# Attention with a gated feed-forward: the second diagonal item is added by VectorE

## The chip, the cores and the metric

The kernel runs on one core of one Trainium2 chip. The metric is the device time of one execution in microseconds; less is better. Five engines work side by side, each through its own queue of instructions in order: TensorE (PE in the profile, PEld for its weight loads), VectorE (DVE), ScalarE (ACT), GpSimd (POOL) and SyncE (SP, which issues the DMAs here). They meet at semaphores.

## The reference

x has two batches of 2048 tokens, 512 wide. From xn, the normalised x, two branches are computed, and the output is x + s * g.

```python
s = attention(xn)        # layer norm with ln_g, ln_b; 16 heads of 32; causal; softmax; Wo, bo
g = silu(ffn(xn))        # ternary w_fc (1280 wide), relu, square, ternary w_proj
return x + s * g
```

In the attention, A = softmax(QK^T / sqrt(32)) with the keys after a query masked out, and the result of a head is A V. The kernel computes exp of the scores without dividing, sums exp(...) over the keys (the denominators), and divides the weighted values by them. The change touches the sum over the keys alone.

## The kernel before

Two blocks follow each other. The front block normalises x, projects Q, K and V and prepares the weights; it ends near 360 us. The attention block, `attend_block` (L913), holds everything else, and the change lies in it.

**Quads, groups, items.** The 32 heads of both batches are taken as 8 quads of four heads. In a quad, the 2048 queries are four groups of 512 columns; g says how far along the sequence a group is, k counts all 32 groups. Quads 0 to 6 take g = 0, 1, 2, 3, the last quad 3, 2, 1, 0 (`ORDER`, L53). Keys come in tiles of 128. `attention_items` (L56) cuts a group into items, one for each step n of the block: 4g items of one key tile ahead of the diagonal, with 512 query columns; then the diagonal as three items: the first key tile with all 512 columns; the second with the 384 columns from 128 on ("the diagonal's second item", n - 1 when n is the group's last item); and the third and fourth tile together, with 256 and 128 columns. That is 3, 7, 11 and 15 items for g = 0 to 3, 288 in all. For each item ScalarE writes exp of the scores of four heads into w32, a ring of six slots of 4 x 512 float32 columns (`weights`, L1258).

**The sum over the keys.** An item contributes to the denominators in one of two ways. GpSimd adds an item's four heads elementwise to the sum acc (`add`, L1329), for the items whose key tile is below `summed_keys(g)` (L893): none for g = 0, key tiles 1 to 4 for g = 1, 1 to 8 for g = 2 and 1 to 10 for g = 3 (the first addition takes items 0 and 1 together). The rest goes to TensorE: at the end of the group, `denominators` (L1149) multiplies a matrix of ones with acc (L1159) and with every item that GpSimd left (L1163), all into one PSUM bank. These products are float32 with 128 rows and 32 columns of weights for each of the four heads, so four heads write the four quarters of the bank; one product of the program is two instructions in the trace. VectorE copies the bank to den (`take_sums`, L1402) and takes the reciprocals in four parts (L1413); GpSimd multiplies (L1350) and writes the two halves of the result (L1354).

**Three banks in turn.** The bank of the denominators is one of three, mx_ps. They serve in strict turns: rounds of scores for the row maxima (`maxima`, L1115, its matmul is L107), the transposed maxima (`transpose_maxima`, "rows", L1125), the sums (L1149) and the output projection (L1167). `bank_turns` (L873) numbers the turns. Turn e on TensorE waits until VectorE has taken turn e - 3 (`turn`, L1085); VectorE takes a round with a reduction (`reduce`, L1379: L117, or L115 at the diagonal, where a second short instruction reads the accumulator).

**The order in a step.** Each engine's queue is written out step by step. A step of TensorE has: the scores of item n + 2, first half; round part 0; feed-forward, first half; round part 1; the rows' turn, if one is due; feed-forward, second half; round part 2; the scores' second half; round part 3; `weighted(n)` (L1131, matmul L1145); at the end of a group `denominators(n)`; round part 4. A part has no round, one or two. VectorE goes through the same five parts: the reductions of part 0, then of part 1, then the rows (L1397, L1399) and in two steps of 18 the gate (L1433), then parts 2 and 3; in part 4 first reciprocals and the copy of the sums, then the reductions. GpSimd in a step has an addition if one is due, the feed-forward's `square_tail` (L1345), and at set steps `normalise`, `output_tail` and `gated` (L1359, L1361).

**Who waits for the sums.** The first addition of a group on GpSimd waits for the sums of the group before (L1334), as acc is read by them. ScalarE reuses a slot of w32 six items later, and waits for the item's weighted values, and for the addition that read it or, for what TensorE sums, for the sums (L1263 to L1268).

Of the kernel before, what the change touches and what calls it, by code (L numbers as in the profile page):

```python
# [28 lines left out]
P = 128  # L29
B, S, D = 2, 2048, 512  # L30
H, DH = 16, 32
# [5 lines left out]
G = 512  # L37
JT = G // P
# [11 lines left out]
HQ = 4  # L50
# [16 lines left out]
ITEMS = attention_items()  # L67
# [721 lines left out]
W_RING = 6  # L789
# [14 lines left out]
def rounds_by(n):  # L804

    spans, at = divmod(n + 1, SPAN)
    return min(NR, PRE + 7 * (n + LAG + 1), LEAD + sum(ROUNDS_IN) * spans + sum(ROUNDS_IN[:at]))


def rounds_at(n, part):  # L810

    if n >= N:
        return range(0)
    a, b = (rounds_by(n - 1) if n > -LAG else PRE), rounds_by(n)
    if n == -LAG:
        return range(a, b if part == 0 else a)
    if b - a <= PARTS:
        return range(a + part, min(b, a + part + 1))
    return range(a + (b - a) * part // PARTS, a + (b - a) * (part + 1) // PARTS)
# [9 lines left out]
GROUP_END = {LAST[k]: k for k in range(GROUPS_Q)}  # L829
# [60 lines left out]
TURN = bank_turns()  # L890


def summed_keys(g):  # L893

    return JT * g + (0, 1, 1, -1)[g]
# [14 lines left out]
ADDED = sums_after()  # L910


def attend_block(nc, x, qk_dram, v_dram, xf_dram, gate_dram, o_dram, out, kept):  # L913
# [3 lines left out]
    with ExitStack() as ctx:  # L917
# [3 lines left out]
        def sem(name):  # L921
            return ctx.enter_context(nc.semaphore(name))
# [3 lines left out]
        w32 = sb("w32", [P, W_RING, HQ, G], F32)  # L926
        acc = sb("acc", [P, HQ, G], F32)
        ones = sb("ones_dh", [P, DH], F32)
# [30 lines left out]
        s_set = sem("s_set")  # L959
        s_st, s_exp = sem("s_st"), sem("s_exp")  # L960
        s_av, s_oc = sem("s_av"), sem("s_oc")
        s_add = sem("s_add")
        s_turn, s_taken = sem("s_turn"), sem("s_taken")
        s_mm, s_mh = sem("s_mm"), sem("s_mh")
        s_rec = sem("s_rec")
# [5 lines left out]
        with nc.Block() as block:  # L971
# [112 lines left out]
            def _(pe):  # L1084
# [64 lines left out]
                def denominators(n):  # L1149

                    k, g, _, _ = ITEMS[n]
                    if g:
                        pe.wait_ge(s_add, ADDED[n])
                    if k == 0:
                        pe.wait_ge(s_set, 1)
                    bank = turn(("sums", k))
                    if g:
                        for h in range(HQ):
                            nc.tensor.matmul(bank[DH * h:DH * (h + 1)], ones[:], acc[:, h], start=True, stop=False, skip_group_check=True)  # L1159
                    for m in range(n - 2 - (JT * g - summed_keys(g)), n + 1):  # L1160
                        for key, q0, at in ITEMS[m][2]:
                            for h in range(HQ):
                                last = nc.tensor.matmul(bank[DH * h:DH * (h + 1), q0:G], ones[:], w32[:, m % W_RING, h, at:at + G - q0],  # L1163
                                                        start=(key == 0), stop=(key == JT * g + JT - 1), skip_group_check=True)
                    last.then_inc(s_turn, 1)

                def project_out(i):  # L1167
# [88 lines left out]
            @block.scalar  # L1256
            def _(act):
                def weights(n, half):  # L1258

                    cols = ITEMS[n][3]  # L1260
                    if half == 0 and n >= W_RING:
                        old = n - W_RING
                        k, g, parts, _ = ITEMS[old]  # L1263
                        act.wait_ge(s_av, old + 1)
                        if parts[0][0] < summed_keys(g):
                            act.wait_ge(s_add, ADDED[old])
                        else:
                            act.wait_ge(s_turn, TURN["sums", k] + 1)  # L1268
                    for h in (2 * half, 2 * half + 1):
                        act.wait_ge(s_st, HQ * n + h + 1)  # L1270
                        nc.scalar.activation(w32[:, n % W_RING, h, 0:cols], st_ps[:, (HQ * n + h) % 3, 0:cols], ACT.Exp,  # L1271
                                             scale=SCALE).then_inc(s_exp, 1)

                def copy_out(n):
                    k = GROUP_END[n]
                    act.wait_ge(s_av, n + 1)
                    if k >= 2:
                        act.wait_ge(s_ol, k - 1)
                    nc.scalar.activation(o32[:, k % 2], o_ps[:], ACT.Copy).then_inc(s_oc, 1)

                def output_head(k):
                    act.wait_ge(s_on, k + 1)
                    if k >= GROUPS_Q - NG + 2:
                        act.wait_ge(s_turn, TURN["out", JT * (k - (GROUPS_Q - 2 * NG) - 1) - 1] + 1)
                    elif k >= 2:
                        act.wait_ge(st_o[k % 2], 16 * (k // 2))
                    nc.scalar.activation(o_hl[:, k % 2, 0], o32[:, k % 2], ACT.Copy).then_inc(s_oh, 1)

                def relu(a, m):
                    act.wait_ge(s_f1, HT * a + m + 1)  # L1290
                    nc.scalar.activation(r32[:, m % 2], ff_ps[:, 0:FT], ACT.Relu, scale=0.25).then_inc(s_re, 1)  # L1291

                def square(a, m):
                    act.wait_ge(s_re, HT * a + m + 1)
                    if HT * a + m >= 2:
                        act.wait_ge(s_sl, HT * a + m - 1)
                    nc.scalar.activation(q32[:, m % 2], r32[:, m % 2], ACT.Square).then_inc(s_sq, 1)
                    if m == 0 and a:
                        act.wait_ge(s_f2, 2 * a)
                    nc.scalar.activation(s_hd[:, m], r32[:, m % 2], ACT.Square).then_inc(s_sh, 1)  # L1300

                def gate_tanh(a, t):
                    act.wait_ge(s_f2, 2 * a + t + 1)
                    if a:
                        act.wait_ge(st_g[t], 16 * a)
                    nc.scalar.activation(g32[:, t], ff_ps[:], ACT.Tanh, scale=kept["ffn_scale"][:]).then_inc(s_e, 1)

                for n in range(-LAG, N + TAIL):
                    a, at = divmod(n, SPAN)
                    if n - 1 in GROUP_END:  # L1310
                        copy_out(n - 1)
                    if 0 <= n < N and at in (13, 17):
                        gate_tanh(a, (at - 13) // 4)
                    if n + LAG < N:
                        weights(n + LAG, 0)
                    if 0 <= n < N and at < HT:
                        relu(a, at)
                    if n + LAG < N:
                        weights(n + LAG, 1)
                    if 0 <= n < N and at < HT:  # L1320
                        square(a, at)
                    if n in HEAD_AT:
                        output_head(HEAD_AT[n])
# [54 lines left out]
            def _(dve):  # L1378
# [11 lines left out]
                def split_rows(k):  # L1390
                    e = TURN["rows", k]
                    dve.wait_ge(s_turn, e + 1)
                    if k >= 4:
# [5 lines left out]
                    nc.vector.scalar_tensor_tensor(m_rows[:, k % 2, 1], rows, -1.0 / 256, m_rows[:, k % 2, 0],  # L1399
                                                   ALU.mult, ALU.subtract).then_inc(s_taken, 1)  # L1400

                def take_sums(k):  # L1402
                    e = TURN["sums", k]
                    dve.wait_ge(s_turn, e + 1)
                    if k >= 2:
                        dve.wait_ge(s_on, k - 1)
                    nc.vector.tensor_copy(den[:, k % 2], mx_ps[:, e % 3]).then_inc(s_taken, 1)
# [27 lines left out]
                for n in range(-LAG, N + TAIL):  # L1435
                    for part in range(PARTS):
                        if part == 4:
                            for slot in (3, 2, 1, 0):
                                if n - 1 - slot in GROUP_END and GROUP_END[n - 1 - slot] < GROUPS_Q - NG:
                                    reciprocal(GROUP_END[n - 1 - slot], slot)  # L1440
                            if n - 1 in GROUP_END and GROUP_END[n - 1] >= GROUPS_Q - NG:
                                for slot in range(4):
                                    reciprocal(GROUP_END[n - 1], slot)
                            if n in GROUP_END:
                                take_sums(GROUP_END[n])
                        for r in rounds_at(n, part):
                            reduce(r)
                        if part == 1:
                            if n - 1 in MAXIMA_END:
                                split_rows(MAXIMA_END[n - 1])  # L1450
                            if 0 <= n < N and n % SPAN in (13, 17):
                                gate(n // SPAN, (n % SPAN - 13) // 4)
                        if part == 4 and n in OUT_AT:
                            biased(OUT_AT[n])
                    if n in MAXIMA_END:
                        join_maxima(MAXIMA_END[n])
# [48 lines left out]
```

## Time and profile before

| what | value |
|---|---|
| median of 3 runs | 1658.87 us (1657.68 to 1658.91) |
| the profiled execution | 1656.52 us |
| its span, from first to last instruction | 1654.7 us |
| granted TensorE clock, mean of the span | 0.986 of full speed |
| TensorE busy | 1590.4 us (96%) |
| VectorE busy | 1118.1 us (68%) |
| ScalarE busy | 939.3 us (57%) |
| GpSimd busy | 1135.0 us (69%) |

The profiled execution is one run of the program; its own time stands beside its span, and about 1.8 us lie outside the span. Busy time of TensorE is the time in which at least one matmul is under way, from a record whose ends are modelled; matmuls overlap, so the distance between the starts of two of them says more than their lengths. A row of a group of instructions has the line, the engine, the operation, what is written and read with its shape, the count, the busy time of all together and the mean of one, and the engine's idle time just before them with what ended it.

### The profile page before, as it was taken

What the parts mean: (1) busy time and instruction counts of PE and PEld (TensorE: products, weight loads), DVE (VectorE), ACT (ScalarE), POOL (GpSimd) and SP (SyncE); (2) the same over time, 40 slices, a digit from 0 to 9 for tenths busy, and PEclk for the clock granted to TensorE, in tenths of its full rate; (3) what the DMA queues carried; (4) which work ended last, traced back from release to release, by engine and by line L of the source; (5) the groups of instructions that cost most, each with busy time, mean ns of one, the idle gap of its engine ahead of it and who ended that gap; (6) DMA issues with size and microseconds to landing.
All of it is one profiled execution on the core that took longest, in us unless ns stands there. A gap on an engine that the chain in (4) does not pass through costs nothing.

```text
span 1654.7 us, 28807 instructions
## 1 busy us (share of the span) xinstructions
PE 1590.4 (96%) x10801; PEld 736.2 (44%) x10801; DVE 1118.1 (68%) x2457; ACT 939.3 (57%) x1941; POOL 1135.0 (69%) x587
## 2 busy tenths in 40 slices
PE   6899998989999999999999999999999999998987
PEld 4545554534444443544444444444444434343433
DVE  6574545559877877877687777767776777675016
ACT  4355342326575776667576766656675656564641
POOL 2223334106994999499689949895989599797962
PEclk9999999989999999999999999999999999999999
DMA  5454453451013101310311032124213312212135
GB/s 200 159 167 174 140 178 106 123 166 28 33 30 103 36 30 39 78 42 27 105 37 37 19 98 93 62 68 113 80 43 93 104 64 68 82 35 65 52 115 191
DMA packets 118594, 143.96 MB, mean 87 GB/s; under 512 B 8612, under 2 KB 84408, under 8 KB 118456
## 3 DMA queue, kind: packets, MB, share of 16 engines
q1 hardware_dynamic: 118456, 142.12, 27.7%
q8 instruction: 86, 1.41, 0.4%
q14 instruction: 52, 0.43, 0.1%
HBM read 84.16 MB, written 57.67 MB: 86 GB/s over the span
## 4 chain that ended last, share of the span: by engine, by line
PE 57%; POOL 16%; DVE 2%; issue 2%; DMA 1%; ACT 0%; SPq 0%; POOLq 0%; ACTq 0%; DVEq 0%
POOL acc L1339 14%; PE o_ps L1145 12%; PE mx_ps L107 12%; PE st_ps L1109 11%; PE ff_ps L1210 7%; PE ff_ps L1194 6%; PE mx_ps L1163 4%; PE mx_ps L1179 3%; PE st_ps L1112 2%; PE mx_ps L1159 1%; DVE mx L117 1%; POOL s_tl L1345 1%; POOL o L1350 1%; DMA gt<-gate 1%; POOL y L1359 0%
## 5 line engine op out<-in xcount | busy, mean ns | idle before, releaser
L1271 ACT ACTIVATE w<-st_ps 128x512 f32<-128x512 f32 (+1 forms) x1152 | 596.0, 571 | 376.5 <-PE st_ps L1109 205.7
L1339 POOL TENSOR_TENSOR acc<-acc,w 128x2048 f32<-128x2048 f32 x152 | 688.9, 4532 | 6.2
L117 DVE TENSOR_REDUCE mx<-mx_ps 128x1 f32<-128x512 f32 x752 | 502.6, 685 | 132.3 <-PE mx_ps L107 124.3
L107 PE MATMUL mx_ps<-kb,qc 96*128 96x512 f16 (+2 forms) x1232 | 423.0, 353 | 6.2 <-PEq L258 5.2
L1109 PE MATMUL st_ps<-qc,kb 98*128 98x512 f16 (+3 forms) x1280 | 355.8, 351 | 15.6 <-ACT w L1271 15.4
L1145 PE MATMUL o_ps<-w,vq 128*32 128x512 f32 (+3 forms) x2560 | 294.1, 541 | 0.0
L115 DVE CUSTOM_DVE_ANT_0 mx_ps<-mx_ps,mask_qk 128x128 f32<-128x128 f32 x480 | 235.7, 495 | 56.6 <-PE mx_ps L107 53.9
L1345 POOL TENSOR_TENSOR s_tl<-q,s_hd 128x256 f16<-128x256 f32 x160 | 107.1, 673 | 166.2 <-ACT s_hd L1300 166.1
L107 PEld LDWEIGHTS mx_ps<-kb,qc 96*128 96x128 f16 x1232 | 117.7, 97 | 216.3 <-DVE mx L117 68.3
L1109 PEld LDWEIGHTS st_ps<-qc,kb 98*128 98x128 f16 x1280 | 118.5, 99 | 169.3 <-ACT w L1271 99.5
L1194 PE MATMUL ff_ps<-xf,fc_T 128*128 128x256 f16 x1280 | 189.7, 273 | 0.0
L1194 PEld LDWEIGHTS ff_ps<-xf,fc_T 128*128 128x128 f16 x1280 | 123.3, 98 | 54.5 <-issue 0.5
L392 POOL TENSOR_SCALAR qk_head<-qk 128x512 f16<-128x512 f32 x64 | 46.0, 724 | 136.6 <-ACT qk L455 127.1
L1339 POOL TENSOR_TENSOR acc<-w 128x2048 f32<-128x2048 f32 x24 | 108.7, 4530 | 42.4 <-PE mx_ps L1163 31.8
L1210 PE MATMUL ff_ps<-proj_T,s_hd 128*128 128x512 f16 x320 | 121.4, 379 | 5.1 <-POOL s_tl L1345 5.0
L1210 PE MATMUL ff_ps<-proj_T,s_tl 128*128 128x512 f16 x320 | 121.1, 378 | 0.0
L455 ACT ACTIVATE qk<-pjs,qk_bias,unscale 128x512 f32<-128x512 f32 x64 | 49.6, 777 | 124.6 <-PE pjs L751 122.3
L1413 DVE RECIPROCAL den<-den 128x128 f32<-128x128 f32 x128 | 118.5, 937 | 0.0
L547 DVE TENSOR_TENSOR qk_tail<-qk,qk_head 128x512 f16<-128x512 f32 x64 | 47.1, 740 | 89.7 <-POOL qk_head L392 89.6
L1145 PEld LDWEIGHTS o_ps<-w,vq 128*32 128x32 f32 x2560 | 53.8, 108 | 102.8 <-issue 84.9
L1112 PE MATMUL st_ps<-mask_kq,identb 128*128 128x128 bf16 x512 | 97.5, 222 | 0.0
L1291 ACT ACTIVATE r<-ff_ps 128x256 f32<-128x256 f32 x160 | 61.5, 384 | 57.1 <-PE ff_ps L1194 56.9
(145 smaller groups left out, 1830.0 us busy)
## 6 DMA issues: line engine op xcount, KB each, us to landing
xin<-in_L_attn_X SPq DMA_DIRECT2D x8, 1024.0 KB, 7.0
qk_split<-qk_head SPq DMA_DIRECT2D x64, 128.0 KB
qk_split<-qk_tail SPq DMA_DIRECT2D x64, 128.0 KB
v_split<-v SPq DMA_DIRECT2D x32, 256.0 KB, 4.1
qc<-qk_split SPq DMA_DIRECT2D x32, 256.0 KB, 3.9
vq<-v_split SPq DMA_DIRECT2D x16, 512.0 KB, 5.0
xf<-xf_split SPq DMA_DIRECT2D x16, 512.0 KB, 3.8
gate<-g SPq DMA_DIRECT2D x32, 256.0 KB, 2.1
```

What stands on the lines that cost most here:

```text
L107: return nc.tensor.matmul(bank[:, 0:w], q[0:96, h, i * P:(i + 1) * P], k[0:96, h, 0:w], start=True, stop=True)
L115: return nc.vector.tensor_tensor_reduce(bank[:, 0:w], bank[:, 0:w], kept["mask_qk"][:, G - w:G], 1.0, -BIG, ALU.add, ALU.max, mx[:, k % 2, ...
L117: return nc.vector.tensor_reduce(mx[:, k % 2, c, JT * h + i:JT * h + i + 1], bank[:, 0:w], AX.X, ALU.max)
L1109: last = nc.tensor.matmul(to, kb[0:98, u % 2, h, key * P:(key + 1) * P], qc[0:98, k % Q_RING, h, q0:G], start=True, stop=not diagonal)
L1112: last = nc.tensor.matmul(to[:, 0:P], kept["identb"][:], kept["mask_kq"][:], start=False, stop=True)
L1145: last = nc.tensor.matmul(o_ps[d, q0:G], vq[:, key, d], w32[:, n % W_RING, h, at:at + G - q0], start=(key == 0), stop=(key == JT * g + JT ...
L1194: last = nc.tensor.matmul(ff_ps[:, 0:FT], kept["fc_T"][:, k, m * P:(m + 1) * P], xf[:, t, k], start=(k == 0 and t == 0), stop=(k == KT - 1 ...
L1210: last = nc.tensor.matmul(ff_ps[:], w[:, m, t * P:(t + 1) * P], kept["proj_T"][:, m], start=(m == 0 and w is s_hd), stop=(m == HT - 1 and ...
L1271: nc.scalar.activation(w32[:, n % W_RING, h, 0:cols], st_ps[:, (HQ * n + h) % 3, 0:cols], ACT.Exp, scale=SCALE).then_inc(s_exp, 1)
L1339: nc.gpsimd.tensor_tensor(acc[:], first[:], w32[:, n % W_RING], ALU.add).then_inc(s_add, 1)
L1345: nc.gpsimd.tensor_tensor(s_tl[:, m], q32[:, m % 2], s_hd[:, m], ALU.subtract).then_inc(s_sl, 1)
L1413: nc.vector.reciprocal(den[:, k % 2, c], den[:, k % 2, c]).then_inc(s_rec, 1)
```

## The change

VectorE gets one addition per group, `add_second`. It adds the diagonal's second item (384 columns of four heads) to columns 128 to 511 of acc; for g = 0, where there was no acc, it writes the sum of the first two diagonal items into these columns. It stands in VectorE's queue in the group's last step, part 1, ahead of that part's reductions. It waits for the item's exponentials and, for g > 0, for GpSimd's last addition of the group; for g = 0 for the sums of the group before. `denominators` waits for it instead of GpSimd, and leaves out the product of the second item; for g = 0 it multiplies acc's 384 columns and the first 128 columns of the first item in place of 512 and 384 columns. ScalarE waits for it before it reuses the second item's slot.

```diff
-                    if g:
-                        pe.wait_ge(s_add, ADDED[n])
+                    pe.wait_ge(s_second, k + 1)
...
+                    for h in range(HQ):
+                        d = slice(DH * h, DH * (h + 1))
+                        if g:
+                            nc.tensor.matmul(bank[d], ones[:], acc[:, h], start=True, stop=False, skip_group_check=True)
+                        else:
+                            nc.tensor.matmul(bank[d, P:G], ones[:], acc[:, h, P:G], start=True, stop=False, skip_group_check=True)
+                    if g == 0:
                         for h in range(HQ):
-                            nc.tensor.matmul(bank[DH * h:DH * (h + 1)], ones[:], acc[:, h], start=True, stop=False, skip_group_check=True)
-                    for m in range(n - 2 - (JT * g - summed_keys(g)), n + 1):
+                            nc.tensor.matmul(bank[DH * h:DH * (h + 1), 0:P], ones[:], w32[:, (n - 2) % W_RING, h, 0:P],
+                                             start=False, stop=False, skip_group_check=True)
+                    for m in list(range(n - 2 - (JT * g - summed_keys(g)), n - 1) if g == 3 else ()) + [n]:
...
                             act.wait_ge(s_add, ADDED[old])
+                        elif parts[0][0] == JT * g + 1:
+                            act.wait_ge(s_second, k + 1)
...
+                def add_second(n):
+
+                    k, g, _, _ = ITEMS[n]
+                    dve.wait_ge(s_exp, HQ * n + HQ)
+                    if g:
+                        dve.wait_ge(s_add, ADDED[n])
+                        first = acc
+                    else:
+                        if k:
+                            dve.wait_ge(s_turn, TURN["sums", k - 1] + 1)
+                        first = w32[:, (n - 1) % W_RING]
+                    nc.vector.tensor_tensor(acc[:, :, P:G], first[:, :, P:G], w32[:, n % W_RING, :, 0:G - P], ALU.add).then_inc(s_second, 1)
...
+                        if part == 1 and n in GROUP_END:
+                            add_second(n - 1)
                         for r in rounds_at(n, part):
                             reduce(r)
```

## Rows read from the trace of the kernel before

**Rows 1.** The page: TensorE's busy time, and the chain that ended last.
```profile
PE 1590.4 (96%) x10801; PEld 736.2 (44%) x10801; DVE 1118.1 (68%) x2457; ACT 939.3 (57%) x1941; POOL 1135.0 (69%) x587
...
PE 57%; POOL 16%; DVE 2%; issue 2%; DMA 1%; ACT 0%; SPq 0%; POOLq 0%; ACTq 0%; DVEq 0%
```

**Rows 2.** One stretch: busy us of each engine, clock, DMA share, GB/s.
```profile
675.00:820.00 145.00, 143.94 (x1056) 63.62 (x1057) 112.90 (x258) 99.15 (x214) 121.36 (x50) 1.00 0.16 47
```

**Rows 3.** The waits: us in total, times, longest.
```profile
DVE den L1407 <- PE mx_ps L1163: 80.3, 32, 8.4
...
POOL acc L1339 <- PE mx_ps L1163: 31.8, 21, 10.5
```

**Rows 4.** Timeline, end of a group 2: start, us, engine, line, [idle before].
```profile
749.19 4.53 POOL L1339 TENSOR_TENSOR acc<-acc,w 128x2048 f32<-128x2048 f32 x1
...
753.68 1.16 POOL L1354 TENSOR_TENSOR o_hl<-o,o_hl 128x512 f16<-128x512 f32 x1
...
754.02 0.14 DVE L115 DVE_READ_ACCUMULATOR2_ANT mx<- 128x1 f32 x1
...
754.33 0.69 DVE L117 TENSOR_REDUCE mx<-mx_ps 128x1 f32<-128x512 f32 x1 [0.17 <-PE mx_ps L107]
...
754.79 1.30 POOL L1345 TENSOR_TENSOR s_tl<-q,s_hd 128x256 f16<-128x256 f32 x2
...
755.27 0.38 PE L107 MATMUL mx_ps<-kb,qc 96*128 96x512 f16 x1
...
756.26 1.04 PE L1159 MATMUL mx_ps<-acc,ones_dh 128*32 128x512 f32 x8
...
757.12 1.48 PE L1163 MATMUL mx_ps<-w,ones_dh 128*32 128x384 f32 x24
...
758.66 0.69 DVE L1407 COPY den<-mx_ps 128x512 f32<-128x512 f32 x1 [2.07 <-PE mx_ps L1163]
```

**Rows 5.** Grouped lines, shapes apart: busy us, mean ns, idle before.
```profile
L117 DVE TENSOR_REDUCE mx<-mx_ps 128x1 f32<-128x512 f32 x752 | 502.6, 685 | 132.3 <-PE mx_ps L107 124.3
...
L1163 PE MATMUL mx_ps<-w,ones_dh 128*32 128x384 f32 x256 | 26.5, 486 | 0.0
...
L505 DVE TENSOR_REDUCE amax<-qc 128x1 f32<-128x2048 f32 x3 | 6.8, 2277 | 0.0
...
L1428 DVE TENSOR_TENSOR y<-y,xt 128x512 f32<-128x512 f32 x8 | 5.5, 692 | 0.3
```

**Rows 6.** Timeline, end of a group 3: two reductions, then the sums.
```profile
815.68 1.29 DVE L117 TENSOR_REDUCE mx<-mx_ps 128x1 f32<-128x512 f32 x2 [0.31 <-PE mx_ps L107]
...
817.02 1.04 PE L1159 MATMUL mx_ps<-acc,ones_dh 128*32 128x512 f32 x8
```

**Rows 7.** Timeline, end of the kernel: VectorE beside GpSimd.
```profile
1632.82 1.27 POOL L1350 TENSOR_TENSOR o<-o,den 128x512 f32<-128x512 f32 x1 [9.85 <-DVE den L1413]
...
1633.34 1.29 DVE L1426 TENSOR_TENSOR y<-y,gt 128x512 f32<-128x512 f32 x1
```

**Rows 8.** Timeline, end of a group 0.
```profile
829.33 0.67 POOL L1345 TENSOR_TENSOR s_tl<-q,s_hd 128x256 f16<-128x256 f32 x1 [3.55 <-ACT s_hd L1300]
...
829.72 0.14 DVE L115 DVE_READ_ACCUMULATOR2_ANT mx<- 128x1 f32 x1
...
832.01 2.34 PE L1163 MATMUL mx_ps<-w,ones_dh 128*32 128x512 f32 x32
```

**Rows 9.** Timeline, end of a group 1.
```profile
709.60 0.69 DVE L117 TENSOR_REDUCE mx<-mx_ps 128x1 f32<-128x512 f32 x1 [0.85 <-PE mx_ps L107]
709.75 1.18 POOL L1354 TENSOR_TENSOR o_hl<-o,o_hl 128x512 f16<-128x512 f32 x1
710.21 0.29 DVE L115 CUSTOM_DVE_ANT_0 mx_ps<-mx_ps,mask_qk 128x128 f32<-128x128 f32 x1
710.86 0.69 POOL L1345 TENSOR_TENSOR s_tl<-q,s_hd 128x256 f16<-128x256 f32 x1
...
711.97 1.04 PE L1159 MATMUL mx_ps<-acc,ones_dh 128*32 128x512 f32 x8
```

More of the change, by code:

```diff
@@ L961, in attend_block @@
         s_av, s_oc = sem("s_av"), sem("s_oc")
-        s_add = sem("s_add")
+        s_add, s_second = sem("s_add"), sem("s_second")
         s_turn, s_taken = sem("s_turn"), sem("s_taken")
@@ L1156, in denominators @@
                     bank = turn(("sums", k))
-                    if g:
+                    for h in range(HQ):
[5 more added lines that the diff above has]
+                    if g == 0:
                         for h in range(HQ):
-                            nc.tensor.matmul(bank[DH * h:DH * (h + 1)], ones[:], acc[:, h], start=True, stop=False, skip_group_check=True)
-                    for m in range(n - 2 - (JT * g - summed_keys(g)), n + 1):
+                            nc.tensor.matmul(bank[DH * h:DH * (h + 1), 0:P], ones[:], w32[:, (n - 2) % W_RING, h, 0:P],
+                                             start=False, stop=False, skip_group_check=True)
+                    for m in list(range(n - 2 - (JT * g - summed_keys(g)), n - 1) if g == 3 else ()) + [n]:
                         for key, q0, at in ITEMS[m][2]:
@@ L1163, in denominators @@
                                 last = nc.tensor.matmul(bank[DH * h:DH * (h + 1), q0:G], ones[:], w32[:, m % W_RING, h, at:at + G - q0],
-                                                        start=(key == 0), stop=(key == JT * g + JT - 1), skip_group_check=True)
+                                                        start=False, stop=(key == JT * g + JT - 1), skip_group_check=True)
                     last.then_inc(s_turn, 1)
```

## The prediction, written before the result was known

> **What bounds the kernel now.** I read the engine table and the chain that ended last, then a stretch by itself, the waits, the grouped lines, and last the timeline around group ends. TensorE is busy 96% of the span and stands on 57% of the chain that ended last; GpSimd is on 16% of it [rows 1]. In the stretch from 675 to 820 us, one round through four groups, it is busy 143.9 of 145 us at the full granted clock, VectorE 112.9 and GpSimd 121.4 [rows 2]. What is taken out of TensorE's stream, or put into it as a wait, should reach the end. GpSimd's chains do not break this: of the 24 first additions of a group, 21 are released by the products of the sums before [rows 3]. A GpSimd-bound group thus begins when TensorE ends the last one, and hands a shift on.
>
> VectorE looks free at this very place: before each of the 32 copies of the denominators it waits for TensorE, 80.3 us in all [rows 3], 2.5 us each. That could cover added work on VectorE. The order of its queue decides whether it does, and I judge that it mostly doesn't.
>
> **What goes.** Every group end loses the product of 384 columns of four heads (group 0: 512 + 384 columns become 384 + 128, the same difference). The 512-column product of four heads takes 757.12 - 756.26 = 0.86 us of stream [rows 4]; 384 columns are 0.64 us. The mean of one instruction, 486 ns [rows 5], is of no use: four heads run beside each other. 32 x 0.64 = 20.6 us, all on TensorE's path.
>
> **What comes.** One VectorE addition per group, 128 x 1536 float32, both inputs in SBUF. The trace has this operation at 512 elements: 692 ns. The reductions give the slope: 685 ns for 512 and 2277 for 2048 elements, 1.04 ns each [rows 5]. So 0.692 + 1024 x 0.00104 = 1.75 us; the bounds are those rows themselves, 0.69 and 2.28 (at the first no end would be held by more than the saving; at the second each of 27 ends below would cost 0.5 more, 14 us in all), and I take 1.75, near the middle of the slope, which these rows give for the same engine and type. 32 x 1.75 = 56 us more on VectorE, which has idle time for it in total, but not at the right moment.
>
> **Where it stands.** The addition is queued in the last step of a group after the reduction of the first round of scores (r0) and ahead of those of r1, r2, r3. Behind it wait these reductions, and for them TensorE: three banks take turns, so a turn may start only when the turn three before it has been taken. A step has some 3.7 us on TensorE; its last matmul before the sums and the sums themselves depend on r1 or r0. I work one of each kind with two handoffs: VectorE's instructions in a row advance 0.60 us for one of 0.69 (two in 1.29, [rows 6]), and from VectorE's end to the matmul released by it I take 0.15 us, an estimate: rather more than twice the 0.06 us between the end of the sums (758.60) and VectorE's copy (758.66, [rows 4]).
>
> *Group 2 (six ends with a turn for the maxima's rows between r1 and r2).* r0 is reduced at 754.16; GpSimd's last addition was over at 753.72 [rows 4]. So the addition may begin at 754.1. But GpSimd works on o_hl from 753.68 to 754.84. What happens then is seen at the end of the trace: VectorE's y times gt, also two SBUF inputs, began at 1633.34 under a GpSimd operation that ended at 1634.09, and took 1.29 us, 0.75 of waiting and 0.54 of work, against 0.69 alone [rows 7, 5]. So it starts when GpSimd's ends and saves 0.15 of its length: 754.84 + 1.75 - 0.15 = 756.44. r1's reduction ends 757.05. Matmul r3 (755.27 before) needs r1's bank: 757.20, 1.93 later. The sums follow at 758.19 and last 0.64 less: net +1.29 us. Six: +7.7.
>
> *Group 0 (six ends, the same order of turns).* r0 is reduced at 829.86, GpSimd ends at 830.00 [rows 8], the addition at 831.6, r1 at 832.2. Matmul r3 stands as far before the sums (832.01) as in group 2 (0.99), at 831.02, and comes at 832.35: +1.33 - 0.64 = +0.69. Six: +4.1.
>
> *Group 1 (six, no rows' turn).* r0 is reduced at 710.29; GpSimd's o_hl lasts to 710.93; the addition ends at 712.53. r1 is 128 wide and done at 712.88; the sums take over r1's bank and start at 713.03 for 711.97 [rows 9]: +1.06 - 0.64 = +0.42. Six: +2.5.
>
> *Group 3 (seven).* r0 is reduced at 816.37, GpSimd is idle, the addition ends at 818.05; the sums wait for it until 818.20 for 817.02 [rows 6]: +1.18 - 0.64 = +0.54. Seven: +3.8.
>
> *The rest.* The first two ends, with seven rounds in the step, like group 0: +1.4. One end of group 2 without a rows' turn: about -0.1. The last four have no or early rounds, the addition is under TensorE's own work and all of the saving stays: -2.6.
>
> Sum: 7.7 + 4.1 + 2.5 + 3.8 + 1.4 - 0.1 - 2.6 = +16.8 us. After the sums VectorE was idle before and is idle still (2.07 us before the copy at 758.66 became about 1), so the lag ends there and nothing grows from end to end. The waits on ScalarE's side cost nothing: the slot of the added item is free earlier than before, and it is asked for three steps later.
>
> The profiled execution took 1656.5 us; 1656.5 + 16.8 = 1673.3. The median of the runs is 2.35 us above it, so the forecast is 1675.7, rounded to 1676.
>
> The Trainium skill has the rule behind the long y times gt (SBUF, State Buffer; Who interferes with whom): a VectorE instruction with two SBUF inputs contends with a GpSimd instruction that reads SBUF, and whichever comes second is blocked for the whole of the other. By that rule this addition meets GpSimd at each end of groups 1 and 2; the 1.29 for 0.69 us agrees. A chip without it is the second rival.
>
> **The rivals.**
> - *The addition is hidden* (faster). If r1's bank or the sum isn't what TensorE waits for, or if TensorE's stream has gaps after it that absorb 1 to 2 us per end, only the saving shows: 1658.9 - 20.6 = 1638. For it: the 80.3 us of VectorE's idle time, and that by GpSimd's last addition (753.72) there are 2.5 us to the sums. Against it: the idle time lies behind the reductions that the addition holds up. The point from which it decides: r1 must be reduced by 755.12, 0.15 before matmul r3, and the addition alone would end at 755.85.
> - *No contention.* Then group 2 has the addition at 755.85, r1 at 756.46, r3 at 756.61: +0.70; group 1 has r1 at 712.35, sums at 712.5: -0.1. Sum 4.2 + 4.1 - 0.8 + 3.8 + 1.4 - 0.1 - 2.6 = +10.0: 1669. For it: the two long ones of the trace are few.
> - *The addition waits for GpSimd's whole queue.* In group 2 two s_tl follow directly, to 756.09: addition at 757.69, r3 at 758.45, net +2.54; in group 1 s_tl to 711.55, net +1.04. Sum +28: 1687. Against it nothing but the one case of [rows 7], where VectorE got in after one operation, with none queued behind it.
> - *Half of the delay is absorbed.* After a hold ScalarE and GpSimd have caught up, and the GpSimd-bound stretches late in groups 3 may give back some. About +8: 1667. Against it: the additions of a group start only at the sums' end.
>
> **Chances.** Forecast (1671 to 1681) 0.45; no contention, or something between, 0.17; half absorbed 0.10; whole queue 0.10; hidden 0.13; no net effect, where saving and delay cancel, 0.05. A measurement of this kernel tells 0.2% (3.3 us) from no change. From the cases: slower 0.82 (the first four), same 0.05, faster 0.13. The range is 1661 to 1686: its top takes in a longer addition (half of the way to 2.28 us adds some 7 us over 27 ends), its low end the absorbed case with no contention. The likeliest case's own range is 1671 to 1681.
>
> **What would show it.** In the changed profile: the addition 32 times, 1.75 us alone and about 2.4 as recorded at the ends of groups 1 and 2; the matmuls of the scores' rounds waiting for VectorE in the last step; in group 3 the products of acc released by the addition; VectorE's wait for the sums down from 80.3 us to between 25 and 45; the stretch 675 to 820 longer by some 3 us. Wrong: if the step's matmuls before the sums keep their distances, or if the time from one sums' end to the next shrinks by 0.64.

## The result and the profile after

The change makes the kernel slower: 1676.55 us in the median of four runs (1672.78 to 1679.59) for 1658.89, ratio 1.0113 with a 95% interval of 1.0093 to 1.0134. The profiled execution took 1676.37 us, 19.85 more than the profiled one of before.

The page of the kernel after, its engines and its chain, to be held against [rows 1]:

```profile
PE 1577.1 (94%) x10609; PEld 730.3 (44%) x10609; DVE 1179.2 (70%) x2489; ACT 940.2 (56%) x1941; POOL 1153.7 (69%) x587
...
PE 45%; POOL 21%; DVE 7%; issue 5%; DMA 1%; ACT 0%; SPq 0%; POOLq 0%; DVEq 0%; ACTq 0%
```

TensorE has 192 matmuls fewer and is busy 13 us less, while the span is 20 us longer: the time lies in waits, not in work. On the chain that ended last VectorE's share went from 2% to 7%, though VectorE is no fuller than 70%, and GpSimd's from 16% to 21%.

The grouped lines of the kernel after (count, then busy us and mean ns), the addition in its two forms:

```profile
L1421 DVE TENSOR_TENSOR acc<-acc,w 128x1536 f32<-128x1536 f32 x24 | 52.3, 2177 | 3.2 <-POOL acc L1347 3.2
...
L1421 DVE TENSOR_TENSOR acc<-w 128x1536 f32<-128x1536 f32 x8 | 15.1, 1888 | 0.0
```

Undisturbed it takes 1.75 us, as the row in group 3 below shows; the means are longer. One row of the waits of the kernel before, which the rows ahead of the prediction don't have, and the waits of the kernel after (us in total, times, longest):

```profile
PEld mx_ps L107 <- DVE mx L117: 68.3, 96, 0.8
```

```profile
PEld mx_ps L107 <- DVE mx L117: 92.0, 109, 2.2
...
POOL acc L1347 <- PE mx_ps L1169: 44.3, 20, 10.8
DVE den L1428 <- PE mx_ps L1169: 41.6, 32, 2.9
...
PE mx_ps L107 <- DVE mx L117: 17.7, 16, 1.7
PEld mx_ps L1159 <- DVE acc L1421: 17.2, 13, 1.7
```

VectorE's wait for the sums fell from 80.3 us [rows 3] to 41.6: it does use the time. The price is in the first row and the last two: TensorE's weight loads wait longer for reductions, up to 2.2 us at once where it was 0.8, and TensorE now waits for reductions ahead of a round's matmul, and ahead of acc's products for the addition. The last two were not among the larger waits before.

The timeline of one end of group 2, to be held against [rows 4]:

```profile
606.91 1.16 POOL L1362 TENSOR_TENSOR o_hl<-o,o_hl 128x512 f16<-128x512 f32 x1
...
607.26 2.42 DVE L1421 TENSOR_TENSOR acc<-acc,w 128x1536 f32<-128x1536 f32 x1
...
608.02 2.81 POOL L1353 TENSOR_TENSOR s_tl<-q,s_hd 128x256 f16<-128x256 f32 x2
...
609.60 0.68 DVE L117 TENSOR_REDUCE mx<-mx_ps 128x1 f32<-128x512 f32 x1
...
610.34 0.39 PE L107 MATMUL mx_ps<-kb,qc 96*128 96x512 f16 x1 [1.66 <-DVE mx L117]
...
611.33 1.04 PE L1159 MATMUL mx_ps<-acc,ones_dh 128*32 128x512 f32 x8
612.19 0.83 PE L1169 MATMUL mx_ps<-w,ones_dh 128*32 128x256 f32 x16
612.95 0.39 PE L107 MATMUL mx_ps<-kb,qc 96*128 96x512 f16 x1
```

It reads as a chain: GpSimd's o_hl runs to 608.07, the addition begun at 607.26 lasts to 609.68, the reduction of r1 to 610.28, and matmul r3 starts 0.06 us later after 1.66 us of nothing. The two s_tl of GpSimd take 2.81 us here, 1.30 before [rows 4]: they are held by the addition in their turn.

The other three kinds of end, in the same timeline, groups 1, 3 and 0 in this order:

```profile
713.56 1.19 POOL L1362 TENSOR_TENSOR o_hl<-o,o_hl 128x512 f16<-128x512 f32 x1
...
714.03 2.97 DVE L1421 TENSOR_TENSOR acc<-acc,w 128x1536 f32<-128x1536 f32 x1
...
714.67 0.70 POOL L1353 TENSOR_TENSOR s_tl<-q,s_hd 128x256 f16<-128x256 f32 x1
...
717.41 1.06 PE L1159 MATMUL mx_ps<-acc,ones_dh 128*32 128x512 f32 x8 [1.43 <-DVE mx L115]
...
823.95 1.75 DVE L1421 TENSOR_TENSOR acc<-acc,w 128x1536 f32<-128x1536 f32 x1
...
825.75 1.07 PE L1159 MATMUL mx_ps<-acc,ones_dh 128*32 128x512 f32 x8 [0.89 <-DVE acc L1421]
...
837.91 1.81 DVE L1421 TENSOR_TENSOR acc<-w 128x1536 f32<-128x1536 f32 x1
...
840.38 0.39 PE L107 MATMUL mx_ps<-kb,qc 96*128 96x512 f16 x1 [1.08 <-DVE mx L117]
```

In group 1 the addition outlasts o_hl and the s_tl behind it; in group 3 nothing is in its way and acc's products wait for it alone; in group 0 it is again the bank of r1.

Not every end of a group has the same neighbours. In group 2 at k = 22 GpSimd is idle, and the addition takes its bare 1.75 us:

```profile
1234.45 1.75 DVE L1421 TENSOR_TENSOR acc<-acc,w 128x1536 f32<-128x1536 f32 x1
...
1237.27 0.67 POOL L1353 TENSOR_TENSOR s_tl<-q,s_hd 128x256 f16<-128x256 f32 x1 [3.83 <-ACT s_hd L1308]
```

**An account by ends.** The copy of the denominators stands once at each end. The distance from one copy to the next, minus the same distance in the kernel before, gives what each end costs or wins. I worked these out from the starts of the 32 copies in each trace. All are in us, and a minus is a gain; k are the group's numbers, and * marks an end with a stretch at TensorE's lower clock.

| ends | predicted | after | no addition | one input | addition alone | acc last | later | both |
|---|---|---|---|---|---|---|---|---|
| group 0, k = 8 | +0.69 | +0.61 | -0.64 | +0.47 | +1.26 | +0.62 | +0.45 | +0.45 |
| group 1, k = 9 | +0.42 | +0.98 | -0.65 | -0.25 | +1.63 | +0.91 | +0.46 | -0.88 |
| group 1, k = 21 | +0.42 | +0.30 | -0.65 | -0.24 | +0.94 | +0.25 | -0.19 | -0.93 |
| group 2, k = 6 | +1.29 | +1.19 | -0.65 | +0.52 | +1.88 | +1.21 | +0.36 | -0.29 |
| group 2, k = 10 | +1.29 | +2.85* | -0.65 | +0.53 | +3.55* | +1.18 | +0.36 | -0.29 |
| group 3, k = 11 | +0.54 | +0.45 | -0.66 | +0.44 | +1.10 | -0.65 | +1.62 | -0.67 |
| last quad, k = 29 | -0.64 | -0.62 | -0.63 | -0.62 | +0.02 | -0.61 | -0.64 | -0.63 |

### The profile page after: what moved, and what is told of

Its sections match the earlier page's. It is cut to its first block, busy times and chain, and to the rows that moved or that the text cites. A ratio compares the mean times of both kernels' runs of the same rounds, so it can differ in the third digit from the quotient of the medians.

```text
span 1674.6 us, 28493 instructions
## 1 busy us (share of the span) xinstructions
PE 1577.1 (94%) x10609; PEld 730.3 (44%) x10609; DVE 1179.2 (70%) x2489; ACT 940.2 (56%) x1941; POOL 1153.7 (69%) x587
## 4 chain that ended last, share of the span: by engine, by line
PE 45%; POOL 21%; DVE 7%; issue 5%; DMA 1%; ACT 0%; SPq 0%; POOLq 0%; DVEq 0%; ACTq 0%
POOL acc L1347 17%; PE o_ps L1145 10%; PE mx_ps L107 9%; PE st_ps L1109 8%; PE ff_ps L1216 6%; PE ff_ps L1200 3%; DVE mx L117 3%; PE mx_ps L1185 2%; PE mx_ps L1169 2%; PE st_ps L1112 2%; DVE acc L1421 2%; PE mx_ps L1159 1%; DVE den L1434 1%; POOL s_tl L1353 1%; POOL y L1367 1%
## 5 line engine op out<-in xcount | busy, mean ns | idle before, releaser
L117 DVE TENSOR_REDUCE mx<-mx_ps 128x1 f32<-128x512 f32 x752 | 502.7, 685 | 129.2 <-PE mx_ps L107 121.3
L107 PE MATMUL mx_ps<-kb,qc 96*128 96x512 f16 (+2 forms) x1232 | 423.1, 353 | 24.4 <-DVE mx L117 17.7
L1353 POOL TENSOR_TENSOR s_tl<-q,s_hd 128x256 f16<-128x256 f32 x160 | 119.7, 752 | 160.0 <-ACT s_hd L1308 160.0
L1441 DVE SCALAR_TENSOR_TENSOR y<-mx_ps,out_scale,out_bias 128x512 f32<-128x512 f32 x32 | 23.9, 747 | 99.2 <-PE mx_ps L1185 99.2
```

The lines of the kernel that those rows point to most:

```text
L107: return nc.tensor.matmul(bank[:, 0:w], q[0:96, h, i * P:(i + 1) * P], k[0:96, h, 0:w], start=True, stop=True)
L117: return nc.vector.tensor_reduce(mx[:, k % 2, c, JT * h + i:JT * h + i + 1], bank[:, 0:w], AX.X, ALU.max)
L1353: nc.gpsimd.tensor_tensor(s_tl[:, m], q32[:, m % 2], s_hd[:, m], ALU.subtract).then_inc(s_sl, 1)
```

## The experiments

**No addition.** Is the saving on the path, and are the holds the addition's?

```diff
-                    nc.vector.tensor_tensor(acc[:, :, P:G], first[:, :, P:G], w32[:, n % W_RING, :, 0:G - P], ALU.add).then_inc(s_second, 1)
+                    if k == 0:
+                        nc.vector.tensor_tensor(acc[:, :, P:G], first[:, :, P:G], w32[:, n % W_RING, :, 0:G - P], ALU.add).then_inc(s_second, 1)
+                    else:
+                        nc.vector.tensor_copy(spare[:, 0:1], w32[:, n % W_RING, 0, 0:1]).then_inc(s_second, 1)
```

> The addition is left out at 31 of the 32 ends (a copy of one element stands in its place, with the same waits), so the sums lack the diagonal's second item; VectorE's copy of the sums is a maximum with 1 instead, which keeps the reciprocals finite. Everything else is as in the changed kernel. My theory: nothing holds TensorE at the ends, and the whole of 32 x 0.64 us shows: 1638 us (1636 to 1641). Rival (products of 384 columns are beside the path, the change's loss is extra work elsewhere): within 4 us of 1659.

Measured: 1639.49 us, where the kernel before took 1657.36 beside it, ratio 0.9893 (0.9878 to 0.9908). Of the 30 ends from k = 2 on, 28 win 0.61 to 0.66 us each. At these ends the products' 0.64 us are fully on TensorE's path, and all that the change costs beyond them, some 37 us (1676.55 - 1639.49), belongs to the addition.

**Addition alone.** The same sum from the other side.

```diff
-                    for m in list(range(n - 2 - (JT * g - summed_keys(g)), n - 1) if g == 3 else ()) + [n]:
+                    for m in range(n - 2 - (JT * g - summed_keys(g)), n + 1):
```

(and for group 0 the products of before. This kernel is the one of before with the addition put in; ScalarE waits for the slot of the second item as before the change.)

> The addition stays with its waits, but TensorE multiplies all items as before the change, so that the second item counts twice in groups 1 to 3 and the addition is unused in group 0. My theory: the holds are the same as in the changed kernel and the products come on top, 32 x 0.64 us: 1697 us (1693 to 1701). Rival (the hold and the products overlap, TensorE has slack at the ends): 1677 to 1685.

Measured: 1698.65 us, ratio 1.0247 (1.0231 to 1.0263). From k = 2 on, 25 of the 30 ends are 0.63 to 0.70 us longer than in the changed kernel, from +0.45 to +1.10 in group 3 for instance. The others have a reason that the trace shows for three of them: at k = 13 and 17 the addition took 2.30 us in place of 2.97, and at k = 14 TensorE kept its full clock, so that this end is 0.68 us shorter. Hold and products add up; they don't cover each other.

**One input.** What part of the holds is waiting for GpSimd?

```diff
-                    nc.vector.tensor_tensor(acc[:, :, P:G], first[:, :, P:G], w32[:, n % W_RING, :, 0:G - P], ALU.add).then_inc(s_second, 1)
...
+                    else:
+                        nc.vector.tensor_reduce(spare[:], w32[:, n % W_RING, :, 0:G - P], AX.X, ALU.max).then_inc(s_second, 1)
```

> In place of the addition VectorE reduces the second item's 4 x 384 columns (one SBUF input, 1.7 us), at 31 of 32 ends; the sums lack the second item, and the copy is a maximum with 1. My theory: the holds of the banks stay, what goes is the waiting for GpSimd, 0.6 to 1.2 us at each end of groups 1 and 2: 1666 to 1669 us. Rival (contention costs nothing, the recorded 2.4 us are overlap): 1675 to 1678. Rival (contention is all of the cost): below 1645.

Measured: 1663.04 us, ratio 1.0039 (1.0024 to 1.0054): below my interval by 3 us. The grouped lines of this kernel:

```profile
L1425 DVE TENSOR_REDUCE spare<-w 128x4 f32<-128x1536 f32 x31 | 54.1, 1746 | 3.2 <-POOL acc L1348 3.2
```

With one SBUF input the instruction takes 1746 ns on average over all 31 ends, beside the same GpSimd operations that stretch the addition to 2177. Group 1 falls from +0.98 to -0.25, group 2 from +1.19 to +0.52, group 3 with an idle GpSimd keeps its +0.44. So there are two costs, and this run separates them: the place in the queue, which still eats the whole saving here, and the contention with GpSimd, which the ends put at some 11 us. The reduction also writes 4 columns where the addition writes 1536, so this run doesn't tell whether the second input or the output is what contends. The 3 us that I missed match in size the two stretches at the lower clock (below), which this kernel doesn't have; no run shows that they are the same 3 us.

**Acc last.** Is TensorE held by the bank or by the sum?

```diff
-                    pe.wait_ge(s_second, k + 1)
...
                         for key, q0, at in ITEMS[m][2]:
                             for h in range(HQ):
+                                nc.tensor.matmul(bank[DH * h:DH * (h + 1), q0:G], ones[:], w32[:, m % W_RING, h, at:at + G - q0],
+                                                 start=first, stop=False, skip_group_check=True)
+                            first = False
+                    pe.wait_ge(s_second, k + 1)
+                    for h in range(HQ):
+                        d = slice(DH * h, DH * (h + 1))
+                        if g:
+                            last = nc.tensor.matmul(bank[d], ones[:], acc[:, h], start=False, stop=True, skip_group_check=True)
```

> Only the order of the products in the sums is changed: the items first, acc last, and the wait for the addition right ahead of acc's products. The addition stays ahead of part 1's reductions. My theory: at the ends of groups 0, 1 and 2 TensorE is held by the bank of round r1, not by the sum, so nothing is won there; at the seven ends of group 3 the addition is ready before the other products are through and 1.2 us are won each: 1668 us (1666 to 1671). Rival (the wait for the addition is what holds all ends): 1645 to 1655.

Measured: 1668.19 us, ratio 1.0066 (1.0049 to 1.0084), as my theory had it and far from the rival. Groups 0, 1 and 2 stay at +0.62, +0.91 and +1.21; group 3 turns from +0.45 to -0.65, and its seven ends win 7.9 us together for 8.4 forecast. The two stretches at the lower clock are missing as well (k = 10 has +1.18 for +2.85), some 3 us that the theory had not counted; what it had right is the ends, and the total within its interval is in part luck. An end of group 3 in the timeline of this kernel:

```profile
822.87 1.75 DVE L1424 TENSOR_TENSOR acc<-acc,w 128x1536 f32<-128x1536 f32 x1
...
823.60 2.55 PE L1164 MATMUL mx_ps<-w,ones_dh 128*32 128x512 f32 x32
825.96 1.04 PE L1171 MATMUL mx_ps<-acc,ones_dh 128*32 128x512 f32 x8
```

The addition ends at 824.62, and its products are needed at 825.96 only. Here the sum was the hold; in the other groups it was the bank.

**Later.** Is it enough to move the addition?

```diff
-                        if part == 1 and n in GROUP_END:
+                        if part == 2 and n in GROUP_END:
                             add_second(n - 1)
```

> Only the addition's place in VectorE's queue is changed: behind part 1's reductions, rows and gate, ahead of part 2's. The order of the products (acc first) and all waits stay. My theory: r1's bank no longer holds TensorE, but the sums now wait for a later addition: at group 3 it ends 2.2 us after the old start of the sums (+1.7 us net each), at group 2 some 1.5 (+1.0), at group 0 about 1.0 (+0.5), at group 1 0.5 to 1.2 (0 to +0.7); 1679 us (1674 to 1684). Rival (only the banks hold TensorE, the later place frees it): 1645 to 1655.

Measured: 1685.54 us, ratio 1.0180 (1.0161 to 1.0199), slower than the change itself and 1.5 us above my interval. The timeline of an end of group 3 in this kernel, the addition and the first product of the sums:

```profile
825.95 1.75 DVE L1421 TENSOR_TENSOR acc<-acc,w 128x1536 f32<-128x1536 f32 x1
...
827.75 1.07 PE L1159 MATMUL mx_ps<-acc,ones_dh 128*32 128x512 f32 x8 [2.08 <-DVE acc L1421]
```

The hold of the sum grew from 0.89 to 2.08 us, +1.62 net, as forecast (1.7). At three of the seven ends of group 3 (k = 7, 15, 23) it is +3.1 to +3.3, with TensorE at its lower clock, and group 3 costs 16.8 us in place of 11.9. The last four ends cost 3.6 us more, for which I had no term. Group 2 cost +0.36 an end and not +1.0, which takes some 4 us off again. The theory is borne out at the ends of group 3 that kept the clock (+1.6, +1.6, +1.5 at k = 3, 11 and 27, and +2.3 at k = 19) and in group 0 (+0.45 for +0.5), but not by the total.

**Both.** Both edits at once.

> Both at once: the addition ahead of part 2's reductions, and the products of the items first, those of acc last. My theory: neither the bank nor the sum holds TensorE for long; group 3 -0.64 us an end, group 1 -0.3, group 2 +0.3, group 0 +0.4 (VectorE is late with the copy and the reciprocals), the last four -0.6: 1653 us (1650 to 1657), a little faster than before the change. Rival (56 us more work on VectorE cost time wherever they stand): 1662 or more.

Measured: 1648.74 us for 1656.35, ratio 0.9965 (0.9951 to 0.9979): faster than before the change, and 1 us better than my interval. At the ends group 0 costs 0.45 us, groups 1, 2 and 3 win 0.88, 0.29 and 0.65 at most of theirs, and in the last quad k = 30 and 31 cost 1.29 and 0.99. The waits of this kernel:

```profile
PEld mx_ps L107 <- DVE mx L117: 76.3, 116, 0.8
...
DVE den L1431 <- PE mx_ps L1171: 13.2, 11, 2.5
```

No wait of a round's weights for the reduction of L117 is longer than 0.8 us, as before the change, and VectorE waits 13.2 us at 11 ends for the sums, for 41.6 at 32. Most of the 56 us of additions is thus covered: what decides is that neither a reduction nor a product which TensorE needs soon stands behind the addition. The cover isn't complete: group 2 wins 0.29 of its 0.64 us, and group 0 still costs 0.45 us an end. The group 1 after it wins 0.88, 0.24 more than the products are worth, so about half of that 0.45 is regained; with group 0 as before the change (the last kernel below) group 1 wins 0.65.

**Group 3 alone.** The same, with the addition at the ends of group 3 and in the last quad only.

```diff
+SECOND = [k for k in range(GROUPS_Q) if ORDER[k // NG][k % NG] == 3 or k >= GROUPS_Q - NG]
...
```

(Behind the mark: every use of the addition asks whether its group is in SECOND, and `denominators` takes its form of before where it isn't.)

> The addition is made only at the seven ends of group 3 and in the last quad (four ends), with the place and the order of the run before this one; all other ends are as before the change. My theory: 11 ends win 0.64 us each and nothing is paid elsewhere: 7 us less than the kernel before, 1650 us for its 1657 to 1659. Rival (VectorE's later reductions give it back): within 2 us of before.

Measured: 1655.27 us for 1656.35, ratio 0.9987 (0.9976 to 0.9997). A miss: 1 us won by the medians, 2 by the ratio, for 7 forecast. The ends of group 3 won 0.63 to 0.67 us but one, as forecast; but k = 30 and 31 cost 1.29 and 0.99 for the 0.64 that each was to win. k = 30 is taken up below, with the clock. For k = 31 the timeline of this kernel shows why:

```profile
1619.89 0.69 DVE L1478 SCALAR_TENSOR_TENSOR g<-g,ff_ps 128x512 f32<-128x512 f32 x1 [1.69 <-ACT g L1338]
...
1620.49 2.31 DVE L1445 TENSOR_TENSOR acc<-w 128x1536 f32<-128x1536 f32 x1
...
1622.86 0.85 PE L1194 MATMUL mx_ps<-acc,ones_dh 128*32 128x384 f32 x8 [1.42 <-DVE acc L1445]
```

The later place puts the addition behind the gate, which waits 1.69 us for ScalarE in this step. The ends from k = 1 on add up to 2.9 us won. At k = 0 the profiled execution lost 2.08; all of the front block lies ahead of that copy, and TensorE's clock there differs from execution to execution.

**Groups 1, 2 and 3.** The addition where it wins, and in the last quad at its first place.

```diff
-SECOND = [k for k in range(GROUPS_Q) if ORDER[k // NG][k % NG] == 3 or k >= GROUPS_Q - NG]
+SECOND = [k for k in range(GROUPS_Q) if ORDER[k // NG][k % NG] or k >= GROUPS_Q - NG]
...
-                        if part == 2 and n in GROUP_END and GROUP_END[n] in SECOND:
+                        if part == (2 if n < N - NI else 1) and n in GROUP_END and GROUP_END[n] in SECOND:
```

> As the kernel with the later addition and acc's products last, but groups 0 of the first seven quads are summed as before the change, and in the last quad the addition stands in part 1 again, ahead of the gate (at its last end the gate came first in VectorE's queue and held the sums by 1.4 us). My theory, from the ends of the two kernels before it: groups 1 -0.9 us each, groups 2 -0.3, groups 3 -0.6 at most, group 0 nothing, the last quad -0.6 an end: 10 us less than before the change, 1646 us (1643 to 1649). Rival (what the ends win is given back at the block's end, as with the addition in groups 3 alone): 1652 or more.

Measured: 1648.74 us, where the kernel before took 1658.51 beside it, ratio 0.9948 (0.9933 to 0.9963): 9.8 us less than before the change by the medians, 8.6 by the ratio. The last end wins 0.64 us again, and groups 1, 2 and 3 win 0.65, 0.29 and 0.66 at most of their ends. Of the kernels that add up every item this has the lowest ratio; its interval overlaps that of the run with both edits, so the lead over it is not shown by the times.

**Once more.** The changed kernel again, unchanged.

> The changed kernel once more, for a second profile. The first one has two stretches of 3.4 us at TensorE's lower clock behind a hold of 1.66 us (ends k = 10 and 14), which cost 1.7 and 1.3 us; ends with the same hold have none. If the hold alone decided, they would be at the same ends again; I expect a different number of them (0 to 6), and the time to differ from 1676.4 us by some 1.5 us for each.

Measured: 1681.23 us, where the kernel before took 1656.35 beside it, ratio 1.0150 (1.0132 to 1.0168); its profiled execution took 1683.30. I expected the stretches at the lower clock elsewhere or in another number, and that was wrong: they are at the same two ends, k = 10 and 14. The windows of this execution:

```profile
768.10:771.50 3.40, 3.40 (x36) 1.50 (x32) 0.92 (x3) 0.67 (x2) 0.67 (x1) 0.50 0.20 51
921.70:925.10 3.40, 3.40 (x33) 1.23 (x26) 0.62 (x2) 0.60 (x1) 0.44 (x1) 0.50 0.26 52
```

The column behind GpSimd's is the granted clock, 0.50 of full speed. The attention block took the same time in both executions of this kernel to 0.2 us (1264.1 and 1263.9 from the first copy to the last). Of the 6.9 us by which they differ, 5.7 lie ahead of the first copy and 1.4 behind the last.

## Why the prediction was right, and where it wasn't

The time (1676 for 1676.55) and the mechanism were right: the addition holds up the reductions behind it, or the sum, for longer than three banks leave TensorE room, and the wait that this puts ahead of TensorE is longer than the 0.64 us that it saves. That the two times agree to half a us is luck, for two reasons. Misses cancelled, as the steps below show. And the same kernel measured once more took 1681.23, 24.9 us above the kernel before beside it, where the first measurement has 17.7 and the forecast 16.8; the size of the loss is known to several us only. By the steps:

- *What goes*, 0.64 us an end and all on the path: confirmed by the run without the addition, -0.61 to -0.66 at 28 of 30 ends.
- *What comes*, 1.75 us: measured 1.75 where GpSimd was idle.
- *Group 0*, six at +0.69: +0.61 each. *Group 3*, seven at +0.54: +3.8 us in all, as forecast, but by cancelling: four at +0.43 to +0.47, one at +1.01 where GpSimd's product of y and gt was in the way (k = 19), one at +0.74 and one at +0.23. *Group 2*: +1.19 at k = 6 and 18 for +1.29. The constant shortfall of 0.1 is the handoff: I took 0.15 us from VectorE to TensorE, and the rows show 0.05 to 0.06. At k = 2 and 22 the end cost only +0.80 and +0.73: GpSimd was nearly through or idle, and the addition took 2.03 and 1.75 us where I had it blocked at all six. The +0.73 is what the rival without contention has for this group (+0.70).
- *Group 1*, six at +0.42, is the step that failed in size: +0.98 four times and +0.30 twice, 4.5 us for 2.5. I let the addition in after o_hl. At four ends it waited for s_tl as well, 2.97 us in all for 2.29 at the other two. That was my rival "GpSimd's whole queue", which came true at these four ends (it has +1.04 for them) and not in group 2, where the addition went ahead of both s_tl.
- *The clock* was no term of mine. Ends k = 10 and 14 cost 2.85 and 2.54, for the 1.19 of their like: 3 us more.
- *The lower bound of the addition*, 0.69 us, is misread: I wrote that no end would then be held by more than the saving. By my own steps group 2 would still be held 0.87 us (754.84 + 0.69 - 0.15, then r1 and the handoff, for 755.27), more than 0.64. The sum doesn't use it.
- *The first two ends*: +1.4 forecast, -1.3 measured. k = 1 is +0.83; k = 0 is -2.09, and this is probably the clock again: the last stretch at the lower level ahead of this copy lasted 10.2 us in the profiled execution of after and 13.7 in that of before. In the four traces with 10.2 us this end is at -1.8 to -2.3, in the six others, with 13.7, at +0.1 to +3.9. *The last four*: -2.6 forecast, 0.0 measured: three won 0.61 to 0.64 each and k = 30 lost 1.87. The windows of before and of after, from the copy at k = 29 to that at k = 30:

```profile
1569.40:1610.40 41.00, 33.71 (x231) 14.27 (x230) 6.83 (x9) 16.88 (x37) 31.42 (x17) 0.92 0.35 121
```

```profile
1588.10:1631.00 42.90, 33.45 (x223) 14.11 (x222) 8.52 (x11) 18.07 (x40) 34.62 (x19) 0.88 0.34 117
```

The granted clock was 0.92 before and 0.88 after. In the two runs with 0.2 to 0.3 us less than before at this end (no addition, one input) the lower level lasted as long as before, 6.8 us; in the eight others, with 1.3 to 2.6 us more, it lasted 10.2 or 13.7. That this is the cause is an inference from the coincidence, as no run changed it by itself. Those two are also the only runs without the two-input addition in the last quad, so that the addition brings the longer stretch, or the loss by another way, is not excluded.

The sum by the ends: 3.7 + 4.5 + 9.3 + 3.8 - 1.3 - 0.2 + 0.0 = 19.8 us in the profiled pair, for 16.8 forecast. The difference of 3.0 is group 1 (+2.0), the clock at k = 10 and 14 (+3.0), group 2 without it (-1.4), group 0 (-0.4), the first two ends (-2.7) and the last four (+2.6), which add up to 3 with the rounding.

*The rivals.* Hidden: fell; only the last quad hides the addition in the order as changed. No contention: priced at +10 us, measured +5.7 with one input, and ruled out by the 2.42 and 2.97 us of the addition where GpSimd was at work. Half absorbed: fell as a whole; seen at the pair of groups 0 and 1 in the run with both edits, 0.24 of 0.45 us. In the traces the addition waits behind GpSimd's operations, these wait behind it (1.30 us became 2.81), and a reduction with one SBUF input takes 1.74 to 1.75 us at each of its 31 ends.

The Trainium skill (SBUF, State Buffer; Who interferes with whom) has it that a VectorE instruction with two SBUF inputs contends with a GpSimd instruction that reads SBUF, that one with a single input doesn't, and that the order of issue decides who is blocked. The trace agrees on the first two. On the third it doesn't everywhere: in group 1 the addition had begun 0.64 us ahead of an s_tl (714.03 and 714.67) and waited for this one too, 2.97 us in all.

What stays open is why the addition gets in after one GpSimd operation at some ends and after two at others. In the run with the addition alone the same place in the program gave both, at k = 9 and at k = 13:

```profile
725.30 2.97 DVE L1412 TENSOR_TENSOR acc<-acc,w 128x1536 f32<-128x1536 f32 x1
...
881.19 2.30 DVE L1412 TENSOR_TENSOR acc<-acc,w 128x1536 f32<-128x1536 f32 x1
```

So it isn't fixed by the order of the program alone.

## What to carry to other kernels

Idle time of an engine covers added work only if nothing that the bound engine needs soon stands behind it in the queue: look at where the idle time lies, not how much there is. Moving such work is half of it; what reads its result has to move back too (here acc's products to the end of the sum), and with either edit alone the kernel was slower than before the change (1.0180 and 1.0066). Between VectorE and GpSimd an instruction with two SBUF inputs has to be priced at its own length plus what GpSimd has under way: here 1.75 us became 2.42 behind one operation and 2.97 behind two.

## What was not expected of the hardware

TensorE's clock fell to half (from 2.4 to 1.2 GHz) for 3.4 us right after a hold, inside a block that otherwise ran at the full clock from 380 to about 1500 us. Ahead of the fall TensorE had stood still for 1.66 us. But the ends k = 6 and 18 have holds of 1.62 to 1.66 us and no fall, in both executions. With acc last, four holds of 1.65 to 1.70 us in group 2 brought none; with the addition alone, one of four did. With the later addition three of the seven holds in group 3 brought a fall, all of 2.09 us, and the longest, 2.79, brought none. A hold came before each fall, but a hold of this length doesn't decide it, and what does is open. It costs 1.3 to 1.7 us each time, as much again as the hold.
